# The rows of the last norm: where they are held before the last scaling

**Profile.** How to read it: one execution, slowest core, us unless ns; L and a number is a source line. 1 busy time by engine, 2 the same in 40 slices (tenths; PEclk the granted TensorE clock), 3 DMA queues, 4 the chain that set the end, 5 groups by cost and what they waited for, 6 DMA issues and landing times.

```text
span 5710.8 us, 66095 instructions; the slowest of 8 cores (5692.0 to 5710.8 us)
## 1 busy us (share of the span) xinstructions
PE 5133.5 (90%) x22956; PEld 2308.4 (40%) x23424; DVE 3394.9 (59%) x4082; ACT 529.8 (9%) x794; POOL 506.8 (9%) x952
## 2 busy tenths in 40 slices
PE   6996996997997995599999999999999798998991
PEld 2442442443443442244444444444444343443440
DVE  4555555555555777655555555555555465565787
ACT  0000000000000222211111111111111000000000
POOL 1001001001001000000000000000000010000000
PEclk9998997998998997799999999999999899999995
DMA  9889999889887456655555555555555878889867
GB/s 173 153 153 156 153 155 146 152 152 161 155 155 150 172 177 165 191 108 107 106 108 108 102 106 106 105 105 108 108 105 105 225 187 222 198 184 240 182 161 243
DMA packets 313763, 863.51 MB, mean 151 GB/s; under 512 B 22368, under 2 KB 136672, under 8 KB 302560
## 3 DMA queue, kind: packets, MB, share of 16 engines
q0 software_dynamic: 142656, 480.31, 51.0%
q1 hardware_dynamic: 153120, 311.83, 19.1%
q10 hardware_dynamic: 17664, 67.11, 3.1%
HBM read 1132.19 MB, written 173.67 MB: 229 GB/s over the span
## 4 chain that ended last, share of the span: by engine, by line
PE 85%; DMA 10%; DVE 2%; issue 2%; another core or an unknown queue 1%; POOL 0%; DVEq 0%; ACT 0%; SPq 0%; ACTq 0%; POOLq 0%
PE ps L412 85%; DMA xw<-w2l 3%; DMA hsb<-hs_d 2%; DMA part_d<-r1b 1%; DMA raw<-w1l 1%; DMA xw<-xfm 1%; DMA pt<-part_d 1%; DMA part_d<-x 1%; DMA ob<-part_d 1%; DMA outfm<-ob 1%; DVE xw L556 0%; DVE comb L540 0%; DVE ob L854 0%; DMA x<-xfm 0%
## 5 line engine op out<-in xcount | busy, mean ns | idle before, releaser
L412 PE MATMUL ps<-xw,comb 128*128 128x512 bf16 x12857 | 2887.8, 380 | 67.2 <-DMA xw<-w2l 42.6
L412 PEld LDWEIGHTS ps<-xw,comb 128*128 128x128 bf16 x13120 | 1285.1, 98 | 1618.5 <-issue 82.3
L540 DVE TENSOR_TENSOR comb<-raw,raw 128x2048 bf16<-128x2048 bf16 (+2 forms) x1065 | 1269.3, 1194 | 570.7 <-PE ps L412 369.8
L412 PE MATMUL ps<-xw,raw 128*128 128x512 bf16 x5143 | 1196.5, 383 | 121.3 <-DVE xw L556 115.5
L412 PE MATMUL ps<-hsb,comb 128*128 128x512 bf16 x3372 | 771.7, 385 | 65.0 <-DMA hsb<-hs_d 57.0
L412 PEld LDWEIGHTS ps<-xw,raw 128*128 128x128 bf16 x5248 | 517.3, 99 | 750.6 <-issue 144.1
L833 DVE SCALAR_TENSOR_TENSOR pt<-ps,dsa,pt 128x512 f32<-128x512 f32 x480 | 346.8, 748 | 386.6 <-PE ps L412 326.6
L412 PEld LDWEIGHTS ps<-hsb,comb 128*128 128x128 bf16 x3440 | 339.7, 99 | 482.6 <-issue 89.6
L412 PE MATMUL ps<-hsb,raw 128*128 128x512 bf16 x1348 | 319.1, 386 | 21.8 <-DMA hsb<-hs_d 20.2
L213 POOL DMA_DIRECT2D raw<-w1l x252 | 134.1, 537 | 1531.7 <-PE ps L412 1141.3
L434 ACT COPY t<-ps 128x512 f32<-128x512 f32 x166 | 97.3, 586 | 1526.3 <-PE ps L412 1431.1
(11 more groups left out here) (92 smaller groups left out, 2056.5 us busy)
## 6 DMA issues: line engine op xcount, KB each, us to landing
raw<-w1l POOLq DMA_DIRECT2D x252, 512.0 KB, 10.7
raw<-gwl POOLq DMA_DIRECT2D x172, 512.0 KB, 6.4
raw<-uwl POOLq DMA_DIRECT2D x172, 512.0 KB, 5.5
maskb<-maskl SPq DMA_DIRECT2D x64, 1024.0 KB, 11.0
raw<-dwl POOLq DMA_DIRECT2D x128, 448.0 KB, 8.8
pt<-part_d SPq DMA_DIRECT2D x48, 1024.0 KB, 7.3
part_d<-pt ACTq DMA_DIRECT2D x48, 1024.0 KB, 11.3
hs_d<-hcb SPq DMA_DIRECT2D x43, 896.0 KB, 7.0
```

What stands on the lines that cost most here:

```text
L412: mm = t.matmul(ps[n % 8], left[i][:, k * 128:(k + 1) * 128], right[:, k, :], start=(k == 0), stop=(k == nk - 1))
L540: v.tensor_tensor(comb[i][:, 0:n], raw[b0][u % 2][:, 0:n], raw[b1][u % 2][:, 0:n], op).then_inc(S[f"wc{i}"], 1)
```

**Timings so far.**

| | us |
|---|---|
| median of 3 timed runs | 6106.68 |
| the three runs | 5739.33, 6106.68, 6121.19 |
| the profiled execution | 5712.32 |
| its span, slowest core | 5710.8 |
| spans of the 8 cores | 5692.0 to 5710.8 |

**Computes.**

```python
attn = jnp.einsum('ds,td->st', w1, w2) * sparse_mask
y = jnp.einsum('bds,st->bdt', x, attn) + b2
x = _layernorm(x + gelu(y))                       # x is (2, 4096, 4096)
gate = x_flat @ (gate_w * gate_s).T               # gate_w, up_w: (11008, 4096) int32
up   = x_flat @ (up_w * up_s).T
out  = (silu(gate) * up) @ (down_w * down_s).T    # down_w: (4096, 11008) int32
x = _layernorm(x + out)                           # (x - mean) / sqrt(var + 1e-5), over the 4096 features
```

**Patch.**

`ob` becomes one buffer for each of the 16 pairs. Thirteen of them lie in the seven right-operand buffers, two in each, in the order in which the last unit's products leave these; the other three are the `pt` buffers that the last three pairs were computed in, and those pairs are neither stored to `part_d` nor loaded again. The loads are of whole pairs (1 MB) and wait for the product of the last unit that reads the buffer, and for the pair's own store; they no longer wait for the sums or for stores to the output. VectorE and the output's stores go through the rows as 0, 16, 1, 17, ... instead of 0, 1, 2, ...

```diff
--- before.py
+++ after.py
@@ -123,7 +123,10 @@
         pt = [at(f"pt{k}", STG + 8192 + k * 8192, (2, TOK), F32) for k in range(NPT)]
         sqb = [at(f"sqb{k}", STG + 34816 + k * 4096, (TOK,), F32) for k in range(2)]
 
-        ob = [at(f"ob{k}", STG + 8192 + k * 4096, (TOK,), F32) for k in range(6)]
+
+        NLAST = NPT
+        ob = [at(f"ob{r}", MC + (PROD[r // 2] - 1) * 16384 + r % 2 * 8192, (2, TOK), F32)
+              for r in range(HC - NLAST)] + [pt[(NV - HC + r) % NPT] for r in range(HC - NLAST, HC)]
 
         gsa = at("gsa", CST, (FC,), F32)
         usa = at("usa", CST + 352, (FC,), F32)
@@ -146,7 +149,7 @@
         names += ["silu", "hm", "hsum", "hcast", "hst0", "hst1"]
         names += [f"hs{i}" for i in PROD]
         names += ["pt0", "pt1", "pt2", "pst0", "pst1", "pst2", "sq", "acc"]
-        names += [f"ob{k}" for k in range(6)] + [f"ost{k}" for k in range(6)] + ["omul", "osub"]
+        names += [f"ob{r}" for r in range(HC - NPT)] + ["ost", "omul", "osub"]
         S = {n: stack.enter_context(nc.semaphore(n)) for n in names}
 
         def half(h):
@@ -339,14 +342,11 @@
                         s.wait_ge(S[f"pst{(w - HC) % NPT}"], 16 * ((w - HC) // NPT + 1))
                     s.dma_start(out=pt[w % NPT], in_=part_t[:, w % HC::HC, :]
                                 ).then_inc(S[f"pt{w % NPT}"], 16)
-            for k in range(NPT):
-                s.wait_ge(S[f"pst{k}"], 16 * ((NV + NPT - 1 - k) // NPT))
-            s.wait_ge(S["acc"], 4 * HC)
-            s.wait_ge(S["sq"], 2 * HC)
-            for tc in range(DC):
-                if tc >= 6:
-                    s.wait_ge(S[f"ost{tc % 6}"], 16 * (tc // 6))
-                s.dma_start(out=ob[tc % 6], in_=part_t[:, tc, :]).then_inc(S[f"ob{tc % 6}"], 16)
+            for r in range(HC - NLAST):
+                v = NV - HC + r
+                s.wait_ge(S["pd"], pd_at(UT - 1, PROD[r // 2]))
+                s.wait_ge(S[f"pst{v % NPT}"], 16 * (v // NPT + 1))
+                s.dma_start(out=ob[r], in_=part_t[:, r::HC, :]).then_inc(S[f"ob{r}"], 16)
 
         def pe_norm(t):
 
@@ -481,8 +481,9 @@
                     a.copy(hcb[j % 2][:, 1, :], sg["11"]).then_inc(S["hcast"], 1)
             for v in range(NV):
                 a.wait_ge(S["ev"], ev_at(U3 + v + 1))
-                a.dma_start(out=part_t[:, v % HC::HC, :], in_=pt[v % NPT]
-                            ).then_inc(S[f"pst{v % NPT}"], 16)
+                if v < NV - NLAST:
+                    a.dma_start(out=part_t[:, v % HC::HC, :], in_=pt[v % NPT]
+                                ).then_inc(S[f"pst{v % NPT}"], 16)
                 if v >= NV - HC:
                     w = v - (NV - HC)
                     for q in range(2):
@@ -490,11 +491,11 @@
                             a.wait_ge(S["acc"], 4 * (w - 1) + 2 * q + 2)
                         a.activation(sqb[q], pt[v % NPT][:, q, :], AF.Square).then_inc(S["sq"], 1)
             act_norm(a, 1)
-            for tc in range(DC):
-                a.wait_ge(S["osub"], tc + 1)
-                a.dma_start(out=out_t[:, tc, :], in_=ob[tc % 6]).then_inc(S[f"ost{tc % 6}"], 16)
-            for k in range(6):
-                a.wait_ge(S[f"ost{k}"], 16 * ((DC + 5 - k) // 6))
+            for n in range(DC):
+                r, m = divmod(n, 2)
+                a.wait_ge(S["osub"], n + 1)
+                a.dma_start(out=out_t[:, r + m * HC, :], in_=ob[r][:, m, :]).then_inc(S["ost"], 16)
+            a.wait_ge(S["ost"], 16 * DC)
 
         def dve_norm(v, ln):
 
@@ -848,11 +849,13 @@
                         v.wait_ge(S["sq"], 2 * r + q + 1)
                         v.tensor_add(accq, accq, sqb[q]).then_inc(S["acc"], 1)
             dve_norm(v, 1)
-            for tc in range(DC):
-                o = ob[tc % 6]
-                v.wait_ge(S[f"ob{tc % 6}"], 16 * (tc // 6 + 1))
+            for n in range(DC):
+                r, m = divmod(n, 2)
+                o = ob[r][:, m, :]
+                if r < HC - NLAST:
+                    v.wait_ge(S[f"ob{r}"], 16)
                 v.tensor_mul(o, o, bcs).then_inc(S["omul"], 1)
-                v.wait_ge(S["omul"], tc + 1)
+                v.wait_ge(S["omul"], n + 1)
                 v.tensor_sub(o, o, bcms).then_inc(S["osub"], 1)
 
         with nc.Block() as block:
```

**After the run.** The edit saved 0.5% of the run time.

| | before | after |
|---|---|---|
| median of 5 timed runs, us | 5745.55 | 5706.98 |
| the runs, us | 5739.33, 5740.53, 5745.55, 6106.68, 6121.19 | 5702.31, 5706.62, 5706.98, 5708.39, 6237.42 |
| the profiled execution, us | 5712.32 | 5706.62 |
| its span, slowest core, us | 5710.8 | 5705.1 |
| last stage (first multiply of the last norm to the end of the span), slowest core, us | 98.3 | 82.1 |

The change made the kernel faster by 0.5%: the ratio is 0.995, with a 95% interval of 0.9935 to 0.9965. (The runs above 6100 us are executions in which at least one die ran at a lower clock, and are left out of the ratio.)

The account below looks back on a forecast made before the run. VectorE was to set the end: 5612.5 us, plus 78.7 for 32 pieces and 3.3 for the last store, gives 5694.5 against 5710.8, about 0.3% less. The likeliest time was 6090 us, the range 5690 to 6120.

Parts of the forecast that it names:

- the body: Everything up to the last matmul product: TensorE sets the time at full clock, and the change acts only behind it.
- 13 MB burst: Loads of 13.6 MB for the last norm, starting near 5567 us instead of 5591, on DMA queues nearly idle at 47 to 83 GB/s.
- the rival: Last unit and last norm: slow stores or disturbed products, the latter adding some 10 us; 5721 us, 0.2% slower; no own chance.
- The rival's other half: Last norm's output: stores by themselves move no faster than 175 GB/s, so 16.8 MB again take 96 us; no own chance.
- The sum: From the end of the norm's statistics: 5612.5 + 78.7 + 3.3 for the last store = 5694.5 us, against 5710.8.
- 14.4 us of waits: Last norm before the change: VectorE waiting for late row loads, because only six buffers turned between store and load; these waits go.
- two slices of 386 and 417 GB/s: Rates at which the first buffers were filled before; at these 13.6 MB need about 35 us, there by 5605 or soon after.
- the level: Whole kernel: the median of before, 400 us above its fastest run, was taken to recur after, so the likeliest time is 6090 us.

**Why the prediction had the last stage right and the kernel's time wrong.**

**The main cause of the measured gain.** The last scaling was limited by the DMA engines, and became limited by VectorE. Before, the six buffers were full of loaded rows after 3.1 MB. The DMA engines then stood idle for about 12 us (four slices at 0 GB/s) while the norm's statistics were made, and 13.6 MB of loads had to run beside 16.8 MB of stores: 30.4 MB went at 310 GB/s, and 98.3 us were measured from the first multiply to the end. With eight and with twelve buffers 29.4 and 27.3 MB were left, the rate was again 309 and 310, and the stage took 95.3 and 87.9 us. After the change every row is on chip before the first multiply, and the stage is 32 pieces (a multiply and a subtract) of 2.46 us and one store, 82.1 us. The difference is 16.2 us on the slowest cores of the two profiles. With one buffer for each row as the only change (same stores, same late loads, same 33.5 MB) the stage was 82.0 to 82.1 us on every core, so it is the room that counts. The earlier start of the loads and the three pairs kept on chip added nothing beside it. With both of them kept but six buffers put back, the stage was 92.7 to 95.0 us on the four cores at a clock of 0.952 to 0.954.

**Right: the body stays as it is, and TensorE isn't disturbed.** The prediction had the 13 MB burst under the last unit cost nothing, and gave its cost only to the rival. In the 19.5 us up to the last product TensorE was busy for 19.38 us with 90 matmuls after, beside 277 GB/s of transfers, and for 19.24 us with 88 before, beside 25 GB/s; the granted clock was 1.00 in both. The statistics took 27.5 us, against 28.0. The rival's other half, that stores alone move no faster than 175 GB/s, fell too: they moved 205 GB/s over the stage.

**Right: the stage's new limit and its length.** The sum said 78.7 us for 32 pieces and 3.3 for the last store, 82.0 in all. It measured 82.1.

**Wrong, without effect on the sum: how six buffers cost time.** The prediction put VectorE's 14.4 us of waits on too few buffers turning between store and load, and named no limit of the DMA engines. Worked out as a turn time, as was done after the result (load 7.6 us, piece 2.5, store 7.6, divided by six: 2.95 us a piece), this matches the kernel before, and would have eight buffers go without waits at 82 to 84 us. With eight buffers the stage was 94.7 to 96.7 us, and landing took 10.0 us for loads and 11.1 for stores instead of 7.6. The six-, eight- and twelve-buffer kernels all moved 309 to 310 GB/s in the stage (core 4). So most of the landing time was a queue for the DMA engines, and from six to twelve a buffer was worth the row that it took in while the statistics were made. The forecast of 82 us still held, because with all rows loaded ahead both accounts leave VectorE alone in the stage. The rate isn't a constant, however: with 32 buffers four of the eight cores had as much left to move as with twelve (27.2 to 27.5 MB, against 27.3), moved it at 332 to 335 GB/s, and ended the stage after 82.0 us, where twelve buffers took 86.3 to 89.2. Why was not tried. The Trainium skill, DMA: Bandwidth & Descriptors, section Specifications, gives about 358 GB/s for a core's share of its HBM; the 310 GB/s lies 13% below it. The same page of the Trainium skill, section Issuing engines are not separate DMA queues, says that DMAs started by different engines run on the same 16 DMA engines and interleave; the traces agree, since landing of the stores from ScalarE's queue rose together with that of the loads from SyncE's (7.6 to 11.1 us, and 7.6 to 10.0).

**Wrong: how fast the burst arrives.** The prediction had 13.6 MB in about 35 us from two slices of 386 and 417 GB/s. They needed some 43 us (5576 to 5619 us on the slowest core), 317 GB/s on average. It cost nothing: the last load had landed by 5620 us, and the first multiply came at 5623.

**Wrong: the size for the whole kernel.** The prediction was 0.3% (16 us); the timed comparison gave 0.5%, 20 to 37 us by its interval. The step that failed is that the last stage would be all of the difference between two sets of runs. The last stage gives 16.2 us, and no profile shows where the rest comes from. In a later batch, on one chip, the mean span of a die's four cores (dies with every core at 0.950 or more of the full clock, 12 after against 20 before) was 15.2 us shorter after the change, with an interval of 11.8 to 18.6 and a ratio of 0.9973, which is about what the stage lost. In that batch the kernel with six buffers put back had runs of 5743 and 5757 us, in which two or more cores of one die were granted only 0.940 to 0.947 of the full clock, beside runs of 5699 and 5701 us at 0.952 to 0.955. The first comparison's runs of before (5739 to 5746 us) lie 27 to 33 us above its own profiled execution (5712 us), while those of after lie within 5 us of theirs. A slightly lower clock in the runs of before would do that. It is only argued: their clocks by core are not on record, so the cause of some 12 us, between 28.7 and 16.2, stays open.

**Wrong: the level.** The prediction took the median of three runs of before, two of them 367 and 382 us above the third, for the level that comes again, and said 6090 us. Of five runs after, one was that high (6237), and the median was 5707. The range held both levels, but it was 430 us wide for a question of 16.

**What to carry to other kernels.**

Before reading a "wait for a load" as a lack of buffers alone, look at the DMA share of that stretch. With six to twelve buffers it was 0.93 over the stage (1.01 to 1.02 in its middle), and there a deeper ring helped by what it loaded while the engines would otherwise stand idle: 0.52 MB for each buffer, 1.7 us at 310 GB/s, where 1.5 to 1.9 us were measured. The share alone doesn't name the limit, though: with 32 buffers it was 0.94 on core 4, and VectorE, which waited for nothing, set the 82 us. Sizes between twelve and 32 were not run. Price a stage as the larger of its compute and its remaining bytes over the rate that it really moved, ask whether those bytes can move in every part of it, and look for memory that is dead by then; the matmul operands of the last unit were enough for 26 rows. Where runs scatter by more than the stage is worth, compare the stage in the traces, core by core: after the change it repeated within 0.2 us (before within 4.3) while spans differed by 29.

**What the runs showed of the hardware.**

With loads and stores of 512 KB in both directions on all eight cores, a core moved 300 to 316 GB/s over a whole stage in three kernels (309 to 310 on core 4), and the time to land went from 7.6 to 11 us when more were in flight, at no higher rate. With 32 loads queued at once the eight cores moved 303 to 335 GB/s over the stage, and single slices showed 420. Core 4 of this kernel:

```profile
5599.00:5681.00 82.00, 0.00 (x0) 0.00 (x0) 75.91 (x65) 0.00 (x0) 0.00 (x0) 0.50 0.94 337
```

Core 5 of the same kernel moved 387 GB/s in its first 20 us where core 4 moved 290, and 315 in the next 40 us, when its share had dropped to 0.88, where core 4 moved 379. That one core is fast while the other is slow would fit a supply that the two share, but no experiment tried it. The Trainium skill, HBM Reference, section Specifications (TRN2), says that the two cores of a domain share its bandwidth and that a core streaming alone measures about 425 GB/s, against a share of 358. Slices of 420 and long stretches below 358 would agree with it, but no run here had one core at work alone.
